# Part of a distance weighting computed ahead, in the first pass over the matrix

**Profile.** One profiled execution on the slowest core, in us unless ns is written; L12 is line 12 of the kernel. 1 busy time (PEld: TensorE's weight loads), 2 busy tenths in 40 slices (PEclk: granted clock), 3 DMA queues, 4 the chain that ended last, 5 costly groups with the idle time before them and its releaser, 6 DMA issues. The chain is left out here.

```text
span 6394.6 us, 40968 instructions
## 1 busy us (share of the span) xinstructions
PE 4505.6 (70%) x12075; PEld 2102.7 (33%) x12075; DVE 3917.9 (61%) x3433; ACT 2957.4 (46%) x2085; POOL 1266.5 (20%) x1254
## 2 busy tenths in 40 slices
PE   7873987799992141111129968889988898889888
PEld 3431444444441021111104333333333333333333
DVE  4698778890000117555523367878778777878785
ACT  5000111100000020000013379999999999999995
POOL 0100000006677428777520000000000000000000
PEclk7786998899996555555569989999999999999999
DMA  2793665568880101111013244444444444444441
GB/s 82 321 429 145 250 228 200 202 264 341 303 303 24 65 11 20 17 21 21 19 32 81 59 166 163 163 162 159 155 164 162 160 154 157 170 153 162 159 162 37
DMA packets 151728, 966.86 MB, mean 151 GB/s; under 512 B 43116, under 2 KB 70114, under 8 KB 80242
## 3 DMA queue, kind: packets, MB, share of 16 engines
q1 hardware_dynamic: 96870, 871.94, 37.7%
q0 software_dynamic: 47024, 83.10, 4.2%
q10 hardware_dynamic: 7776, 11.10, 0.5%
HBM read 879.10 MB, written 86.90 MB: 151 GB/s over the span
## 5 line engine op out<-in xcount | busy, mean ns | idle before, releaser
L1672 PE MATMUL m_acc<-m_adj,m_msg 128*128 128x500 f32 x3160 | 1540.5, 640 | 339.8 <-DVE m_adj L1843 337.7
L429 PE MATMUL f_acc<-f_adj,h_items 128*128 128x500 f32 x3160 | 1334.4, 583 | 36.7 <-DMA f_b_user<-b_user 18.3
L1843 DVE SCALAR_TENSOR_TENSOR m_adj<-m_adj,y 128x2500 f32<-128x2500 f32 x320 | 872.4, 2726 | 265.2 <-ACT y L1744 263.6
L1672 PEld LDWEIGHTS m_acc<-m_adj,m_msg 128*128 128x128 f32 x3160 | 641.7, 209 | 1195.0 <-issue 774.9
L1836 DVE SCALAR_TENSOR_TENSOR y<-y 128x2500 f32<-128x2500 f32 x320 | 871.7, 2724 | 16.8 <-ACT y L1739 8.0
L429 PEld LDWEIGHTS f_acc<-f_adj,h_items 128*128 128x128 f32 x3160 | 598.2, 190 | 761.2 <-issue 727.8
L1734 ACT ACTIVATE y<-m_adj,tiny 128x2500 f32<-128x2500 f32 x320 | 748.8, 2340 | 0.7
L1744 ACT ACTIVATE y<-y,minus 128x2500 f32<-128x2500 f32 x320 | 747.8, 2337 | 1.3 <-DVE y L1836 1.3
L1739 ACT ACTIVATE y<-y 128x2500 f32<-128x2500 f32 x320 | 718.4, 2245 | 0.1
L530 DVE TENSOR_TENSOR keys<-keys 128x1024 f32<-128x1024 f32 (+1 forms) x346 | 548.0, 1584 | 269.1 <-ACT keys L499 113.0
L932 POOL DMA_INDIRECT a_got<-d_table,a_index x512 | 605.8, 1183 | 161.2 <-issue 155.7
(11 more groups left out here) (312 smaller groups left out, 3837.9 us busy)
## 6 DMA issues: line engine op xcount, KB each, us to landing
m_adj<-adj_t SPq DMA_DIRECT2D x300, 1250.0 KB, 5.3
f_adj<-adj_t SPq DMA_DIRECT2D x180, 2000.0 KB
d_sums<-f_blank POOLq DMA_DIRECT2D x48, 1056.0 KB, 167.7
f_adj<-adj_t SPq DMA_DIRECT2D x20, 1750.0 KB
e_spread<-d_gates SPq DMA_DIRECT2D x80, 250.0 KB, 5.4
m_adj<-adj_t SPq DMA_DIRECT2D x20, 1000.0 KB, 4.7
d_end_id<-f_place,f_target POOLq DMA_INDIRECT x512
a_got<-d_table,a_index POOLq DMA_INDIRECT x512, 2.4
```

The costliest lines, as they stand in the source:

```text
L429: ins = nc.tensor.matmul(acc[:, 0:UB], s["h"][:, c * CT + k, :], adj[:, c % NBUF, k * UB:(k + 1) * UB], start=(c == 0 and k == 0), stop=False)
L1672: ins = nc.tensor.matmul(acc[:, 0:UB], msg[:, c * MT + k, :], adj[:, c % MBUF, k * UB:(k + 1) * UB], start=(c == 0 and k == 0), stop=(c * ...
L1843: nc.vector.scalar_tensor_tensor(out=r, in0=r, scalar=1.0, in1=v[:, 0:n], op0=ALU.is_lt, op1=ALU.mult).then_inc(weighted, 1)
```

**Starting point.**

| | before |
|---|---|
| time, median of 3 | 6399.86 us |
| span of the profiled execution | 6394.6 us |
| TensorE busy | 4505.6 us (70%) |
| VectorE busy | 3917.9 us (61%) |
| ScalarE busy | 2957.4 us (46%) |
| GpSimd busy | 1266.5 us (20%) |
| data moved | 966.86 MB, 151 GB/s over the span |

**Reference program.**

```python
x = x + relu(adj @ (item_feat @ W_item.T + b_item) + layernorm(x) @ W_user.T + b_user)   # first pass over adj
x = x + graph_gated_experts(layernorm(x), edge_index)       # 524288 edges, sorted by key in the kernel
z = layernorm(x)
sens = exp(-(1.0 / adj - 1.0) ** 2 / (2.0 * 0.5 * 0.5))
x = x + where(adj < 1.0, sens, 0.0) @ (z @ W + B)           # second pass over adj
x = x + top2_of_8_experts(layernorm(x))                     # gelu, hidden width 256
```

**Patch.**

- The chunks of the second pass shrink from 5 tiles to 4, so a block has 20 of them; the matrix buffers go from 8 to 10 and the weight buffers from 4 to 5. `PIECE` maps the 20 chunk positions to the old piece numbers.
- For 7 of the 20 chunks (27 of the 79 tiles) ScalarE computes the weight without the mask already in the first pass, all four steps alone (the square with `Square`), from the matrix tiles that the first pass has loaded, and stores it to DRAM (`w_dram`, 138 MB). A first-pass matrix buffer is loaded anew only when TensorE has used it and ScalarE has taken its logarithm.
- In the sorting part of the first pass the weights of a block stand in ScalarE's program between the two groups of copies (`unturn`) and ahead of the block's end (`finish`).
- The second pass loads those chunks' weights instead of computing them; VectorE still masks and multiplies all 20 chunks, and squares only the 13 others.
- The zero fill of `sums_dram` (50.7 MB) goes from the first pass to `prepare`, which waits for it.

```diff
...
-MT = 5
+MT = 4
 MCH = -(-NT // MT)
-MBUF = 8
-NINV = 4
+MBUF = 10
+NINV = 5
 AHEAD = 2
+EARLY = (1, 4, 7, 10, 13, 16, 19)
+LATE = tuple(c for c in range(MCH) if c not in EARLY)
+NEARLY, NLATE = len(EARLY), len(LATE)
+PIECE = {0: 0, 1: 1, 2: 2, 5: 4, 6: 5, 8: 6, 9: 7, 10: 8, 11: 9, 13: 10, 15: 12, 16: 13, 18: 14, 19: 15}
...
+def chunk_tiles(c):
+    return min(MT, NT - c * MT)
...
+EARLY_TILES = sum(chunk_tiles(c) for c in EARLY)
...
+def early_at(w_dram, ub, c):
...
+    at = sum(chunk_tiles(e) for e in EARLY if e < c) * UB
+    w = chunk_tiles(c) * UB
+    if isinstance(ub, int):
+        return w_dram[ub, :, at:at + w]
+    return w_dram[bass.ds(ub, 1), :, at:at + w].rearrange("o p n -> (o p) n")
...
 def keep(shared, sem):
...
             nc.gpsimd.memset(s["minus2"][:], -2.0)
+            nc.gpsimd.memset(s["minus1"][:], -1.0)
             nc.gpsimd.memset(zero_ids[:], 0).then_inc(zeroed, 1)
...
                                     base=0, pattern=[[-1, P]], channel_multiplier=1).then_inc(consts, 1)
+            nc.gpsimd.memset(blank[:], 0.0).then_inc(blank_made, 1)
+            pool.wait_ge(blank_made, 1)
+            pool.wait_ge(x_in, 16)
+            sums_flat = sums_dram.rearrange("(p c) f -> p (c f)", p=P)
+            with pool.Fori(0, RMAX * STW // BLANK) as i:
+                pool.dma_start(sums_flat[:, bass.ds(i * BLANK, BLANK)], blank[:]).then_inc(blanks_stored, 16)
+            pool.wait_ge(blanks_stored, RMAX * STW // BLANK * 16)
...
             def load(ub, c):
+                before = [e for e in EARLY if e * MT // CT == (c - NBUF) % NCH]
+                if before and not (isinstance(ub, int) and c < NBUF):
+                    hold(sp, logged, NEARLY * ub + (EARLY.index(before[0]) + 1 - (NEARLY if c < NBUF else 0)), held)
                 w = min(CT, NT - c * CT) * UB
...
+            def weigh(ub, first, last):
+                for j, c in enumerate(EARLY):
+                    f, n = c * MT // CT, chunk_tiles(c) * UB
+                    if not first <= f < last:
+                        continue
+                    at = (c * MT - f * CT) * UB
+                    v = early[:, j % 2, 0:n]
+                    done = NEARLY * ub + (j + 1)
+                    hold(act, adj_in[f % NBUF], 32 * ub + 16 * (f // NBUF + 1), held)
+                    act.wait_ge(early_stored[j % 2], 16 * ((NEARLY + 1 - j % 2) // 2) * ub + (16 * (j // 2) + 16))
+                    nc.scalar.activation(v, adj[:, f % NBUF, at:at + n], ACT.Ln, bias=s["tiny"][:, 0:1]).then_inc(logged, 1)
+                    act.wait_ge(logged, done)
+                    nc.scalar.activation(v, v, ACT.Exp, scale=-1.0).then_inc(inverted, 1)
+                    act.wait_ge(inverted, done)
+                    nc.scalar.activation(v, v, ACT.Square, bias=s["minus1"][:, 0:1]).then_inc(squared, 1)
+                    act.wait_ge(squared, done)
+                    nc.scalar.activation(v, v, ACT.Exp, scale=-2.0).then_inc(raised, 1)
+                    act.wait_ge(raised, done)
+                    act.dma_start(early_at(w_dram, ub, c), v).then_inc(early_stored[j % 2], 16)
...
             def unturn(dst, group, sign=None):
...
             with act.Fori(0, BEFORE) as ub:
+                weigh(ub, 0, NCH)
                 finish(ub, True)
...
                 unturn(K[1] if (k - LOGP) % 2 == 0 else K[2], 16 * (k - 13))
+                cut = CUT if k < 19 else CUT + 1
+                weigh(k - 13 + BEFORE, 0, cut)
                 unturn(K[2], 16 * (k - 13) + 8, s["sign"][:, k - 12:k - 11] if k < 19 else None)
+                weigh(k - 13 + BEFORE, cut, NCH)
                 finish(k - 13 + BEFORE, True)
...
             unturn(K[3], 120)
+            weigh(BEFORE + 7, 0, NCH)
             finish(BEFORE + 7, True)
+            weigh(BEFORE + 8, 0, 4)
             unturn(K[1], 128)
             unturn(K[2], 136)
+            weigh(BEFORE + 8, 4, NCH)
             finish(BEFORE + 8, True)
             with act.Fori(BEFORE + 9, NUB - 1) as ub:
+                weigh(ub, 0, NCH)
                 finish(ub, True)
+            weigh(NUB - 1, 0, NCH)
             finish(NUB - 1, False)
             act.wait_ge(r_stored, 16 * NUB + 16)
+            for u in range(2):
+                act.wait_ge(early_stored[u], 16 * ((NEARLY + 1 - u) // 2) * NUB + 16)
...
             nc.gpsimd.iota(place[:], [[1, CH]], base=-CH, channel_multiplier=RMAX).then_inc(place_made, 1)
...
-            nc.gpsimd.memset(blank[:], 0.0).then_inc(blank_made, 1)
-            pool.wait_ge(blank_made, 1)
-            sums_flat = sums_dram.rearrange("(p c) f -> p (c f)", p=P)
-            with pool.Fori(0, RMAX * STW // BLANK) as i:
-                pool.dma_start(sums_flat[:, bass.ds(i * BLANK, BLANK)], blank[:]).then_inc(blanks_stored, 16)
-            pool.wait_ge(blanks_stored, RMAX * STW // BLANK * 16)
             pool.wait_ge(sorted_step, done_rows[20])
...
                              ).then_inc(adj_in[c % MBUF], 16)
...
+            def fetch(ub, c):
+                if c not in EARLY:
+                    return
+                hold(sp, weighted, MCH * ub + (c + 1), held)
+                sp.dma_start(inv[c % NINV][:, 0:width(c)], early_at(w_dram, ub, c)).then_inc(early_in[c % NINV], 16)
...
             for c in range(MCH):
...
                         sp.dma_start(to, of).then_inc(late_in, 16)
+                    for e in range(NINV):
+                        fetch(0, e)
                 if c >= MBUF:
                     sp.wait_ge(adj_used, c - MBUF + 1)
+                    fetch(0, c - NINV)
                 load(0, c)
...
                 for c in range(MCH):
-                    sp.wait_ge(adj_used, MCH * ub + (c - MBUF + 1))
+                    hold(sp, adj_used, MCH * ub + (c - MBUF + 1), held)
+                    if c < NINV:
+                        fetch(ub - 1, c - NINV + MCH)
+                    else:
+                        fetch(ub, c - NINV)
                     load(ub, c)
+            for c in range(MCH - NINV, MCH):
+                fetch(NUB - 1, c)
...
-            def piece(b, c):
+            def piece(b, at):
+                c = PIECE.get(at)
+                if c is None:
+                    return
                 if c == 0:
...
                 n, v = width(c), inv[c % NINV]
-                act.wait_ge(logged, MCH * ub + (c + 1))
+                act.wait_ge(logged, NLATE * ub + (LATE.index(c) + 1))
                 nc.scalar.activation(v[:, 0:n], v[:, 0:n], ACT.Exp, scale=-1.0).then_inc(inverted, 1)
...
                 n, v = width(c), inv[c % NINV]
-                act.wait_ge(squared, MCH * ub + (c + 1))
+                act.wait_ge(squared, NLATE * ub + (LATE.index(c) + 1))
                 nc.scalar.activation(v[:, 0:n], v[:, 0:n], ACT.Exp, bias=s["minus2"][:, 0:1], scale=-2.0).then_inc(raised, 1)
...
                 for c in range(MCH):
-                    then = (ub, c + AHEAD) if c < MCH - AHEAD else None if last else (ub + 1, c + AHEAD - MCH)
-                    if then:
-                        log(*then)
-                    raise_(ub, c)
-                    if then:
-                        invert(*then)
+                    if c in LATE:
+                        m = LATE.index(c) + AHEAD
+                        then = (ub, LATE[m]) if m < NLATE else None if last else (ub + 1, LATE[m - NLATE])
+                        if then:
+                            log(*then)
+                        raise_(ub, c)
+                        if then:
+                            invert(*then)
                     if b is not None:
...
                 n, v = width(c), inv[c % NINV]
-                dve.wait_ge(inverted, MCH * ub + (c + 1))
+                dve.wait_ge(inverted, NLATE * ub + (LATE.index(c) + 1))
                 nc.vector.scalar_tensor_tensor(out=v[:, 0:n], in0=v[:, 0:n], scalar=-2.0, in1=v[:, 0:n],
...
                 n, v = width(c), inv[c % NINV]
-                dve.wait_ge(raised, MCH * ub + (c + 1))
+                if c in EARLY:
+                    mine = [e for e in EARLY if e % NINV == c % NINV]
+                    dve.wait_ge(early_in[c % NINV], 16 * len(mine) * ub + 16 * (mine.index(c) + 1))
+                else:
+                    dve.wait_ge(raised, NLATE * ub + (LATE.index(c) + 1))
                 r = adj[:, c % MBUF, 0:n]
...
                 for c in range(MCH):
-                    if c < MCH - 1:
+                    if c + 1 in LATE:
                         square(ub, c + 1)
-                    elif not last:
+                    elif c == MCH - 1 and not last:
                         square(ub + 1, 0)
...
```

More of the change, by code:

```diff
@@ L112, in stage_views, with prepare @@
             yield v[:, :, 0, :, way, :], v[:, :, 1, :, way, :], way == 0
-def prepare(nc, shared, x_t, item_t, edges, w_item_t, b_item, y0_dram):
+def prepare(nc, shared, x_t, item_t, edges, w_item_t, b_item, y0_dram, sums_dram):
     with ExitStack() as ctx:
@@ L133, in prepare @@
         zero_ids = sb("p_zero_ids", [1, NPAD - N], I32)
```

(28 more changed lines are left out.)

**Predicted.** It took ScalarE to bound the second pass before and TensorE after, at 112 us a block. Savings of 336 and 34 us make 370; 6400 - 370 + 25 for the first pass = 6055, stated as 6050 us, range 5960 to 6140.

**Outcome.** Change in run time: -1.0%.

The kernel after takes 6330.47 us (6327.63 to 6341.72, 4 runs) beside 6399.2 us before on the same chip: ratio 0.990, interval 0.9885 to 0.9914. That is 69 us less, where 350 were forecast, and outside the stated range.

The account below looks back on a forecast made before the run.

Parts of the forecast that it names:

- the expected gain of the second pass: Second pass: 17.7 us saved in each of 19 blocks, 336 us, plus about 34 in block 0, together 370 us.
- ScalarE sets the pace before, and would need about 92 us a block after: Second pass: ScalarE is busy 96.96% of a 129.70 us block; taking out 27 of 79 tiles removes 37.9 us.
- TensorE is next, with 107 us of products at full clock: Second pass: TensorE becomes the limit, with 256 matmul instructions a block at 0.42 us each, 107 us.
- With about 4.5 us of handovers ... I estimate 112 us.: Second pass: block ends, Gelu groups and remaining clock dips add about 4.5 us to TensorE's 107, 112 us a block.
- Block 0, which has no expert pieces, saves about 34 us.: Second pass, first block, without expert work: saves about 34 us, beside 336 us from the 19 other blocks.
- The first pass costs 20 us by a longer sort and slower transfers, the zero fill up to 5.: First pass: 20 us for a longer sort and slower transfers; zero fill hidden or 5 us; 25 us added in all.
- TensorE's blocks stretched, as forecast: End of first pass: stores raise 304 GB/s to some 410, stretching TensorE's last blocks, which end 200 us ahead of the scatters.
- The way to a slower kernel, ScalarE's weights ahead of the sort's copies.: First pass: weights delay the sort's copies by 50 us in each of 9 blocks, 450 us, giving 6480 us; slower had 0.05.

**Why the prediction was wrong.**

The main cause: the expected gain of the second pass did not go to another busy engine but to handovers. ScalarE's relief was real, but three engines that run their programs in order, with five weight buffers between them, now wait for each other around the pieces of the experts and the block's end. A block takes 126.3 us; with the rest of the weight work taken away, loads and expert pieces kept, it takes 110.4 us. Of the 15.9 us between the two, 11.8 are TensorE standing idle (14.8 us a block against 3.0) and 4.1 are slower products (busy 111.4 us a block against 107.4, at a granted clock of 0.96 against 0.98). Of the 14.8 us, 9.6 are waiting for a weighted chunk and 5.1 for Gelus in the middle of the up products, the products that feed the Gelus. Before the change TensorE stood idle for 15.6 us a block: relieving ScalarE by a third of its weights gave back 0.8 us of this, and 2.8 us through faster products. Small shifts of the meeting points alone, with no work taken away, moved the time by 59 us down or 41 us up.

Point by point:

- **ScalarE sets the pace before, and would need about 92 us a block after.** Right. It is busy 731 us in 1000 after, 92.3 us of each 126.3.
- **TensorE is next, with 107 us of products at full clock.** Right. With the remaining weight work removed it was busy 97% of the time at a granted clock of 0.98, and a block took 110.4 us.
- **"With about 4.5 us of handovers ... I estimate 112 us."** This was the forecast length of a block, 107 us plus 4.5, and this step failed: what stands above the 107 us is 19 us, not 4.5. It was sized as if the other engines were always ahead of TensorE; where they are, with the weight work removed, it is some 3 us. The trace after shows in one block 3.0 and 1.6 us at the start, 5.1 us inside the first Gelu group and 1.5 and 1.35 us behind it, and products at half clock after such a gap (3.40 us for four matmul instructions instead of 1.84). ScalarE stands up to 11.2 us in the second group and 5.6 us at the block's start.
- **Why the engines are not ahead.** ScalarE may take a logarithm only when a weight buffer is free, five chunks back, and VectorE stands at the block's end until TensorE has finished. So ScalarE can't put its spare time by. As the limiting engine before, it arrived at the Gelus when the up products had nearly been made (2.1 us of waiting at most in 1000 us); with less work it arrives early and stands there, up to 11.2 us. The Trainium skill, "PSUM — Partial Sum Buffer", section "Engine vs sequencer instructions", says that the queues of ScalarE and VectorE are strictly first in, first out; by that rule nothing behind a Gelu that waits can start, and the trace agrees: no weight function lies in the 11.2 us.
- **Shown by shifts that take no work away.** With ScalarE's second Gelu group one chunk later the kernel took 6272.7 us, 58 less than the change. With VectorE's first weighted chunk made ahead of the block's end it took 6271.5 us, 59 less. With ScalarE's first Gelu group one chunk earlier it took 6278.1 us, 52 less. With TensorE's first up products one chunk later it took 6371.8 us, 41 more: TensorE's wait in the group vanished, but ScalarE then stood 4.7 us in it, and the weighted chunks on both sides came 4.0 and 4.9 us late.
- **Block 0, which has no expert pieces, saves about 34 us.** It saved 21.8 (102.6 to 80.8 us), so this term was too large by 12 us. By the forecast it would have taken 69 us, but ScalarE alone was busy for 73.9 of its 81 us and TensorE for 72.1. With the rest of the weight work removed the block still took 78.7 us, where VectorE waited 30.7 us for the loads of the stored weights.
- **The first pass costs 20 us by a longer sort and slower transfers, the zero fill up to 5.** Right in sum, in part by luck: the scatters' last issue moved from 2177.8 to 2207.7 us, 30 us, and the second pass started 25 us later. The sort had no part in it: its last exchange began at 1427.6 us before and at 1428.4 after, so the weights that stand between the copies did not lengthen it. Nor had the zero fill: the first product of the first pass came at 228.5 us instead of 230.2. The delay came together with a fuller DMA: in 1500 to 1700 us the engines' share rose from 0.83 to 0.97 and the rate from 304 to 393 GB/s, GpSimd issued 136 scatters instead of 143, and its first scatter came 8.5 us later. No run takes the stores alone away, so that they are the cause is argued and not shown. TensorE's blocks stretched, as forecast, and ended some 215 us ahead of the scatters. The Trainium skill, "DMA: Bandwidth & Descriptors", section "Where 436 GB/s comes from", gives 435 GB/s as the ceiling of the fabric; the highest rate here, 431 GB/s at a share of 1.01 in 1440 to 1475 us, agrees. It also says that for transfers between HBM and SBUF a limit of about 358 GB/s binds; the 393 GB/s measured over 200 us are above that, and the measurement decides for this kernel.
- **The way to a slower kernel, ScalarE's weights ahead of the sort's copies.** The forecast had feared 50 us in each of 9 blocks. It didn't happen, as the same two numbers of the sort show: 1427.6 and 1428.4 us.

What stays open: the three helpful shifts were not combined, nor were more weight buffers tried, so it isn't shown how much of the 15.9 us a better order alone would return; each of the shifts returned about 3 us. What the shorter chunks cost by themselves, with 20 handovers a block instead of 16, wasn't isolated either; on ScalarE they cost 41 us of busy time over the pass, 2 us a block, where it had time to spare.

**What to carry to other kernels.**

When an engine at 97% is relieved, don't take the next busiest engine's work plus the old gaps as the new time. List the points where in-order programs meet (a group that needs another engine's products, a buffer that is five chunks back, a closing addition) and ask who will stand there once the order of arrival is reversed. Then measure the floor with the relieved work removed altogether, and shift one meeting point at a time: here three such shifts gained nearly as much each as the whole change, and a fourth lost more than half of it.

**What the runs showed of the hardware.**

Some of TensorE's gaps cost more than themselves, as the products behind them ran at the lower clock: four matmul instructions took 3.40 us behind a gap of 5.1 us (granted clock 0.56), against 1.84 us elsewhere (1.00), and eight took 6.67 us behind one of 4.0 us (0.52) against 3.62. In the kernel after, the products were slower behind none of 39 gaps of 1.5 to 1.7 us, behind 5 of 18 of 2.2 us, behind 11 of 19 of 3.0 us, where the same eight took 3.62 us in one block and 6.51 in the next, and behind all 19 of 5.1 us. Software-issued scatters (983 ns each) came only 5% more slowly with the DMA engines at a share of 0.97: 136 in 200 us instead of 143, each as long as before. Moving the zeros (48 stores of 128 x 2112 fp32, 51.9 MB) beside the first loads brought the first 100 us to 408 GB/s, and the preparation did not become longer: TensorE's first product of the pass came at 228.5 us instead of 230.2.
